# Spike counts of the last group: one of four token tiles moved from VectorE to ScalarE and GpSimd

### What does this kernel compute?

```
mem = 0; for 5 steps:  reset = mem > 1;  mem = 0.9*mem + y - reset;  spike = mem > 1
result = (number of spikes) / 5
```

### Which lines change?

Tile 1 of the last group is counted elsewhere. VectorE goes through tiles 0, 2 and 3 and no longer touches tile 1. ScalarE, behind its last hidden features, waits for tile 1's products, for the bounds and for the last low half, and writes the sign of (bound - y) for each of the five bounds into the buffer of `hid`: five activations of 128x256 out of PSUM, with the bound as a bias of each partition. A sixth activation, Relu of the negated signs over all 1280 columns, turns them into ones and zeros. GpSimd adds the five planes in three additions (planes 2 and 3 onto 0 and 1, then 1 onto 0, then 4 onto 0), each waiting for the one before; ScalarE scales the sum by 1/5 into the buffer of `relu`; GpSimd adds that to the tile's columns of x1. SyncE stores each of the four tiles by itself, in the order 0, 1, 2, 3, where tile 1's store waits for GpSimd and the others for VectorE.

```diff
+        LAST_ON_POOL, LAST_ON_DVE = 1, (0, 2, 3)
+        last_cnt = relu[:, 0, 0:EMB]
+        last_gt = hid[:, :, :].rearrange("p s n -> p (s n)")[:, 0:NUM_STEPS * EMB].rearrange("p (l n) -> p l n", l=NUM_STEPS)
...
+        last_over, last_scaled, last_pool_step = sem("last_over"), sem("last_scaled"), sem("last_pool_step")
...
-            def store_last(first, end):
-                sp.wait_ge(last_step, end * (NUM_STEPS + 1))
-                n, cols = GROUPS - 1, slice(first * EMB, end * EMB)
+            def store_last(t):
+                if t == LAST_ON_POOL:
+                    sp.wait_ge(last_pool_step, 4)
+                else:
+                    sp.wait_ge(last_step, (LAST_ON_DVE.index(t) + 1) * (NUM_STEPS + 1))
+                n, cols = GROUPS - 1, slice(t * EMB, (t + 1) * EMB)
...
-            store_last(0, 2)
-            store_last(2, 3)
-            store_last(3, 4)
+            for t in (0, 1, 2, 3):
+                store_last(t)
-                sp.wait_ge(s, 16 * (GROUPS // RING + 1 + 2 * (n == (GROUPS - 1) % RING)))
+                sp.wait_ge(s, 16 * (GROUPS // RING + 1 + 3 * (n == (GROUPS - 1) % RING)))
...
+            def last_spikes_of_one_tile():
+                t = LAST_ON_POOL
+                mine = x1[:, (GROUPS - 1) % RING, t * EMB:(t + 1) * EMB]
+                over = last_gt
+                pool.wait_ge(last_over, NUM_STEPS + 1)
+                nc.gpsimd.tensor_tensor(over[:, 0:2, :], over[:, 0:2, :], over[:, 2:4, :], ALU.add)\
+                    .then_inc(last_pool_step, 1)
+                pool.wait_ge(last_pool_step, 1)
+                nc.gpsimd.tensor_tensor(over[:, 0, :], over[:, 0, :], over[:, 1, :], ALU.add)\
+                    .then_inc(last_pool_step, 1)
+                pool.wait_ge(last_pool_step, 2)
+                nc.gpsimd.tensor_tensor(over[:, 0, :], over[:, 0, :], over[:, 4, :], ALU.add)\
+                    .then_inc(last_pool_step, 1)
+                pool.wait_ge(last_scaled, 1)
+                nc.gpsimd.tensor_tensor(mine, mine, last_cnt, ALU.add).then_inc(last_pool_step, 1)
+            last_spikes_of_one_tile()
...
+            act.wait_ge(last_y_done, LAST_ON_POOL + 1)
+            act.wait_ge(bound_ready, GROUPS)
+            act.wait_ge(hid_ready, GROUPS * FC)
+            for level in range(NUM_STEPS):
+                nc.scalar.activation(last_gt[:, level, :], last_banks[LAST_ON_POOL][:, 0:EMB], ACT.Sign, scale=-1.0,
+                                     bias=bound[:, (GROUPS - 1) % RING, LAST_ON_POOL, level:level + 1]).then_inc(last_over, 1)
+            act.wait_ge(last_over, NUM_STEPS)
+            nc.scalar.activation(last_gt, last_gt, ACT.Relu, scale=-1.0).then_inc(last_over, 1)
+            act.wait_ge(last_pool_step, 3)
+            nc.scalar.activation(last_cnt, last_gt[:, 0, :], ACT.Copy, scale=1.0 / NUM_STEPS).then_inc(last_scaled, 1)
...
+                done = LAST_ON_DVE.index(t) * (NUM_STEPS + 1)
...
-                    dve.wait_ge(last_step, t * (NUM_STEPS + 1) + level)
+                    dve.wait_ge(last_step, done + level)
-                dve.wait_ge(last_step, t * (NUM_STEPS + 1) + NUM_STEPS)
+                dve.wait_ge(last_step, done + NUM_STEPS)
...
-                    for t in range(TILES):
+                    for t in LAST_ON_DVE:
```

### What did one profiled run look like?

The page is one execution under the profiler, slowest core; times in us unless marked ns, Lnnn a source line. Parts: engine busy times, 40 slices in busy tenths (PEclk is TensorE's granted clock), DMA queues, the critical chain, the costliest instruction groups (busy, mean ns, idle before and its releaser), DMA issues. The chain is left out here.

```text
span 469.1 us, 8195 instructions
## 1 busy us (share of the span) xinstructions
PE 455.9 (97%) x2844; PEld 402.6 (86%) x2844; DVE 358.3 (76%) x922; ACT 281.7 (60%) x521; POOL 239.5 (51%) x196
## 2 busy tenths in 40 slices
PE   8998999999999999999999999999999999999993
PEld 7576788998888899898889989898988989898993
DVE  4767677878878787887878788786878885868667
ACT  3559657566475756657575665757665565656530
POOL 2028465645657554655655465565546553434430
PEclk9999999999999999999999999999999999999998
DMA  8514025252523525252352425244232404040111
GB/s 304 133 45 92 0 46 129 69 135 58 152 46 91 133 66 134 65 144 45 91 136 73 129 69 136 46 120 106 74 86 67 92 1 128 8 125 12 45 46 45
DMA packets 120969, 41.29 MB, mean 88 GB/s; under 512 B 114016, under 2 KB 114656, under 8 KB 120672
## 3 DMA queue, kind: packets, MB, share of 16 engines
q1 hardware_dynamic: 120928, 40.78, 33.9%
HBM read 25.03 MB, written 15.73 MB: 87 GB/s over the span
## 5 line engine op out<-in xcount | busy, mean ns | idle before, releaser
L398 POOL TENSOR_TENSOR hid_l<-hid,hid_h 128x512 fp32r<-128x512 f32 x128 | 166.4, 1303 | 181.9 <-ACT hid_h L452 181.9
L442 ACT ACTIVATE relu<-hid_ps 128x512 f32<-128x512 f32 x128 | 76.3, 596 | 118.4 <-PE hid_ps L893 117.3
L891 PE MATMUL y_ps<-wdn_h,hid_h 128*128 128x256 f32 x480 | 136.2, 284 | 0.1
L893 PE MATMUL y_ps<-wdn_h,hid_l 128*128 128x256 f32 x480 | 135.8, 283 | 0.0
L892 PE MATMUL y_ps<-wdn_l,hid_h 128*128 128x256 f32 x480 | 135.8, 283 | 0.0
L891 PE MATMUL hid_ps<-x2T_h,wup_h 128*128 128x512 f32 x256 | 105.6, 413 | 0.8 <-DVE x2T_l L705 0.8
L892 PE MATMUL hid_ps<-x2T_l,wup_h 128*128 128x512 f32 x256 | 100.9, 394 | 0.0
L893 PE MATMUL hid_ps<-x2T_h,wup_l 128*128 128x512 f32 x256 | 100.0, 391 | 0.0
L891 PEld LDWEIGHTS y_ps<-wdn_h,hid_h 128*128 128x128 f32 x480 | 91.5, 191 | 9.6 <-POOL hid_l L398 5.1
L774 DVE SCALAR_TENSOR_TENSOR cnt<-y_ps,bound,cnt 128x256 f32<-128x256 f32 x240 | 98.6, 474 | 0.2
L892 PEld LDWEIGHTS y_ps<-wdn_l,hid_h 128*128 128x128 f32 x480 | 91.6, 191 | 4.2
(11 more groups left out here) (151 smaller groups left out, 574.1 us busy)
## 6 DMA issues: line engine op xcount, KB each, us to landing
xs<-x_dram SPq DMA_DIRECT2D x15, 512.0 KB, 4.6
out_dram<-x SPq DMA_DIRECT2D x15, 512.0 KB, 2.6
x_blocks<-x SPq DMA_DIRECT2D x56, 128.0 KB, 2.7
x_block<-x_blocks SPq DMA_DIRECT2D x14, 512.0 KB, 3.7
x_block<-x_dram SPq DMA_DIRECT2D x104, 64.0 KB, 2.6
hid<-w_up_dram SPq DMA_DIRECT2D x1, 1024.0 KB, 7.9
x<-w_down_dram SPq DMA_DIRECT2D x1, 1024.0 KB, 10.0
xs<-x_dram SPq DMA_DIRECT2D x2, 256.0 KB, 4.1
```

The source lines that it names most:

```text
L398: nc.gpsimd.tensor_tensor(hid_l[:, i % 2, c, :], hid[:, c % 4, :], hid_h[:, i % 2, c, :].bitcast(f32), ALU.subtract).then_inc(hid_ready, 1)
L442: nc.scalar.activation(relu[:, c % 2, :], hid_ps[c % 2][:, :], ACT.Relu).then_inc(relu_done, 1)
L891: mm(dst, a[0], b[0], start=start, stop=False)
L893: return mm(dst, a[1], b[0], start=False, stop=stop)
```

### How long did it take before?

| | us |
|---|---|
| median of three runs | 473.5 |
| the profiled execution | 470.9 |
| its span, first to last instruction | 469.1 |
| TensorE busy (matmul) | 455.9 (97%) |
| VectorE busy | 358.3 (76%) |
| ScalarE busy | 281.7 (60%) |
| GpSimd busy | 239.5 (51%) |
| granted clock of TensorE, mean | 0.997 |

### What was expected?

VectorE's counting of the last group was taken as the bound. Tile 3's 1.99 gain less 0.14 for the shared reading gave 1.85 off 473.5: 471.65, told as 471.7, range 470.6 to 473.2.

### Faster or slower?

New time over old: 0.9956, so close to no change.

The changed kernel takes 472.15 us in the median of 12 runs (469.41 to 473.81); the kernel before, in 12 runs beside it, 473.5. The ratio is 0.9956 with a 95% interval of 0.9937 to 0.9975, which is 2.1 us less (1.2 to 3.0). The ratio goes by all runs; their means lie 1.98 apart, the two medians only 1.35, as the runs of one kernel scatter by more than the change gives. The forecast was 1.85 less, 471.7 with a range of 470.6 to 473.2.

A forecast was written before the change was run, and what follows sets the result against it.

The forecast's parts named there:

- Products become the bound: Last group's tail: without tile 1, VectorE waits for TensorE, idling 0.93 before tile 2; tile 3 only 0.06 late.
- products later than 461.49: Sign of being wrong: TensorE's last products in the tail end later than 461.49 us in the trace.
- The term for tile 3, 1.99: VectorE's last add of tile 3 ends at 464.67 instead of 466.66, taken alone: 1.99 gained out of 2.94.
- The signs: Tile 1's five ScalarE signs from PSUM: step 0.28, 1.50 in all; with the upper end 2.86.
- Where the two chains meet: VectorE's add of tile 2 stands until GpSimd's third add is through: 0.14 lost, bounds nothing and 0.59.
- The stores: SyncE's four stores go in order 0 to 3, each 0.33 of queue; the fourth costs nothing at the end.
- the cover: How much later tile 1's chain may be before its store delays tile 3's in SyncE's queue: 1.30.
- The sum: VectorE ends at 464.81 instead of 466.66: 1.85 less for the whole kernel, 473.5 to 471.65.
- (a): Rival: a table load ahead of ScalarE's first Sign, 1.28 if exposed; gain 1.4, time 472.1; chance 0.10.
- (b): Rival: late chain, shared SBUF reading delays VectorE's adds of two tiles, 2 x 0.59; gain 0.8, 472.7; chance 0.13.
- (c): Rival: tile 3's store stands behind late tile 1's in SyncE's order; 0.7 slower, 474.2; chance 0.09.
- The measure: Whole-kernel timing: about 0.2% (0.95 us) can be told from no change; three runs lie 1.0 apart.

The follow-up runs named there:

- with the wait: Changed kernel, with GpSimd waiting for both VectorE adds before its last low halves of a step: 468.96, ratio 0.9904; the kernel before with it: 471.10, ratio 0.9953.
- the run with the late chain: Changed kernel plus two more 512-wide GpSimd additions ahead of the three: last product to end 8.0 us; 6.9 with stores in order 0, 2, 3, 1.

### Why was the prediction right, and where its steps missed?

- *Products become the bound.* Right: VectorE idles 0.79 ahead of tile 2 and starts tile 3 0.10 behind its products; relieving it further gave 0.06. One sign of being wrong did appear, products later than 461.49 (463.17): it was written as an absolute time, and the shift of 1.68 lies before the last group. The term for tile 3, 1.99, measured 2.06. The 0.07 is the answer of VectorE to a product, taken as 0.10 from one row, which was 0.04 here (460.29 to 460.33).
- *The signs.* Missed in size: 1.50 forecast, 1.94 measured, a step of 0.37 and not 0.28. The nearest row, a copy of that shape, had no operand read per partition; the run without that operand took 1.49. The Trainium skill (ScalarE: Activation LUTs, section What ACT_TABLE_LOAD costs) has that operand at 93 ns: the trace agrees, with a median of 475 ns for a sign and 390 without it, and the estimate from the page (2.09) was the nearer one. What the prediction worked out from it and did not take, a third add that begins behind VectorE's and no 0.14, is what came.
- *Where the two chains meet.* Missed: 0.14 forecast, nothing measured. With the signs 0.44 later the third add was ready when VectorE's add had begun, 462.96 against 462.93, and GpSimd stood instead (0.97 and not 0.74). That nothing was lost is partly luck: the order hangs on 0.03 us. It came out the same way in the one other trace of this chain beside these adds, with the wait (461.83 against 461.80); whether it does in every execution is not shown. The mechanism held wherever it was met: 0.60 and not 0.42 in the run with short signs, as worked out from the earlier trace rows. The Trainium skill states it as a lock (SBUF — State Buffer, section SBUF: two separate sides): the one that comes first holds the pair for its whole instruction, and VectorE comes into it with two inputs in SBUF (or in a mode that uses two ports, which no run here shows). The runs agree: 0.79 and 0.86 for adds that came second, while the counts, with one input in PSUM, kept their 0.48 beside GpSimd.
- *The stores.* Right in order and in effect; the cover was 0.29 and not 1.30, as the chain took 0.64 longer (0.44 of signs, 0.23 of the third add), VectorE was done 0.2 earlier after its products, and the two stores ahead held the queue 0.15 longer (the second took 0.43 and not 0.33).
- *The sum.* 1.85 against 2.08 in the trace: the difference is the 0.14 of the meeting, the 0.07 of the answer and rounding.
- *Rivals.* (a): no table load stands in the tail; there is one load in the whole trace, 1.28 at 0.73. (b) didn't come about in the changed kernel; in the run with the late chain VectorE's adds of tiles 2 and 3 both met GpSimd's and lost 0.37 and 0.09, less than the 0.59 each that (b) takes. (c)'s point is real: the late chain was slower than before by the tail, 8.0 against 7.6, but nothing in the change makes it late.
- *The measure.* The 1.0 us by which the three runs lay apart was taken as the noise of measuring. It was too small: 12 runs lie up to 4.4 apart. Most of that is the tie; what is left with the wait, 1.0, is as much as the three runs showed and was not followed. That the forecast, 471.7, lies within 0.5 of the measured median is luck in part: its level, 473.5, came from three runs and was also the median of the 12, while two other sessions gave 472.84 and 473.29 for the same kernel.

### What carries over to other kernels?

When an instruction list is what ends last, look up when its inputs come: work taken off it gives back only the distance to the input, here 2.06 of 2.94. A chain put on other engines was free here only where its two-input GpSimd work didn't hold up VectorE's, so each shift of it, an earlier one too, calls for a new look at the overlaps. Where executions of one kernel scatter, compare two traces instruction by instruction up to the first that lasts longer: a wait of a few hundred nanoseconds on an engine with slack settled a tie worth 2.2 us in the kernel before and, by ratios from two sessions, about 2.5 in the changed one.

### What did the runs show of the hardware that I had not expected?

- When GpSimd's two-input work becomes ready 0.04 to 0.06 us after the first of two VectorE adds in a row began, either it or VectorE's second add goes next, from one execution to the next: 0.75 or 1.85 for the pair of adds in the same step of the same code. The lag doesn't tell which: near 0.045 it went either way. In nine traces 23 of 54 such meetings in the six steps went against VectorE.
- A GpSimd row that lasts longer than usual can be waiting: the low half of kv took 1.85 to 1.87 in all twelve of the trace of before, and 1.30 in all twelve once it waited for VectorE.
- Sign needed no table load beside Copy, Relu and Square: the one load of the changed kernel's trace is at 0.73 us.
- A DMA issued 0.05 us behind the end of another's issue took 0.43 to 0.45 of SyncE's queue, a lone one 0.33.
